# Extra dummy matmuls around the projections and in the second feed-forward's first layer of an eight-core macaron block

## What was changed

Dummy matmuls are added at six places, and the order of all other work stays as it is. Behind the first feed-forward 9 stand instead of 4; one follows each half's transposes ahead of the projections; 9 follow the projections. In the second feed-forward alone, 5 dummies of 128 columns stand ahead of the first layer of half 0 and 6 ahead of that of half 1.

```diff
-WARM = (9, 2, 1), 4, (2, 3, 2, 11), 1, 1
+WARM = (9, 2, 1), 9, (2, 3, 2, 11), 1, 1, 9
+START_WARM = 5, 6
...
                 transpose_x(2 * n, 0)
                 if n:
+                    keep_warm(START_WARM[0], P)
                     layer1(n, 0)
                     transpose_x(2 * n, 1)
+                    keep_warm(START_WARM[1], P)
                 else:
...
             feed_forward(0)
             keep_warm(WARM[1])
 
-            for a in range(2):
-                transpose_x(1, a)
+            transpose_x(1, 0)
+            keep_warm(1)
+            transpose_x(1, 1)
+            keep_warm(1)
             pe.wait_ge(s("large_in"), 16)
...
             projection(V_BANK, lg("wv"), "v_ready")
+            keep_warm(WARM[5], bank=SCORE_BANK)
 
             def turn(quarter, e, out):
```

## The program it belongs to

```python
x = x + 0.5 * ffn(layernorm(x))
x = x + attn(layernorm(x))
x = x + 0.5 * ffn(layernorm(x))

def attn(x):                       # 16 heads of 8 features, rotary q and k
    q, k, v = split(x @ w_qkv.T)
    q, k = rope(q), rope(k)
    return (softmax(q @ k.T / sqrt(8)) @ v) @ w_out.T

def ffn(x):
    gf = global_net(x.mean(tokens))            # 128 -> 64 -> 32 -> 1
    out = x
    for _ in range(3):
        tf = coupling_net(out)                 # 128 -> 128 -> 64 -> 32 -> 1, per token
        coupling = 0.1 + adaptive_range * (0.7 * gf + 0.3 * tf - 0.5) * 2
        out = out + coupling * twist(out)
    return out
```

## The kernel as it stood

| | before |
|---|---|
| median of 3 executions | 129.57 us (126.58 to 129.66) |
| profiled execution, its own time | 126.58 us |
| its span, slowest core (core 6) | 124.8 us |
| spans of cores 0 to 7 | 121.1, 121.9, 121.5, 121.7, 122.3, 120.8, 124.8, 121.2 us |
| mean granted TensorE clock of core 6; of core 7 | 0.926; 0.943 |
| busy on core 6: PE, DVE, ACT, POOL | 103.7, 77.8, 76.3, 36.9 us |
| chain that ended last: PE, DVE, ACT, POOL | 56%, 20%, 12%, 4% |

### Its profile

One profiled execution on the slowest core, in us unless ns is written; L12 is line 12 of the kernel. 1 busy time (PEld: TensorE's weight loads), 2 busy tenths in 40 slices (PEclk: granted clock), 3 DMA queues, 4 the chain that ended last, 5 costly groups with the idle time before them and its releaser, 6 DMA issues.

```text
span 124.8 us, 1902 instructions; the slowest of 8 cores (120.8 to 124.8 us)
## 1 busy us (share of the span) xinstructions
PE 103.7 (83%) x677; PEld 49.0 (39%) x677; DVE 77.8 (62%) x194; ACT 76.3 (61%) x163; POOL 36.9 (30%) x69
## 2 busy tenths in 40 slices
PE   6789899559399567989988897989979959998890
PEld 2146466239244223323212222224315526774660
DVE  0662864955749999968899988814202751067642
ACT  4055456621986569999878888888738034224460
POOL 8950889520692300000000000000000270066780
PEclk9999999995959999999999999999999995558997
DMA  3830000000000000000000000000000000000002
GB/s 86 183 92 0 0 5 0 3 0 0 0 3 0 0 0 5 0 0 0 5 0 0 0 0 0 5 0 0 0 0 0 0 3 5 0 3 0 0 0 84
DMA packets 1017, 1.50 MB, mean 12 GB/s; under 512 B 112, under 2 KB 752, under 8 KB 1008
## 3 DMA queue, kind: packets, MB, share of 16 engines
q1 hardware_dynamic: 720, 0.88, 2.9%
q10 hardware_dynamic: 288, 0.51, 1.7%
HBM read 1.13 MB, written 0.26 MB: 11 GB/s over the span
## 4 chain that ended last, share of the span: by engine, by line
PE 56%; DVE 20%; ACT 12%; POOL 4%; issue 3%; DMA 2%; DVEq 0%; POOLq 0%; ACTq 0%
PE ps L920 13%; PE ps L908 10%; DVE nmax L503 8%; ACT probs L686 6%; PE ps L738 5%; PE ps L715 3%; PE ps L751 3%; PE ps L745 3%; PE ps L880 3%; DMA x<-x 2%; PE ps L934 2%; PE ps L731 2%; PE ps L725 2%; DVE stats L354 2%; PE ps L756 2%
## 5 line engine op out<-in xcount | busy, mean ns | idle before, releaser
L503 DVE TENSOR_REDUCE nmax<-ps 128x2 f32<-128x1024 f32 x32 | 37.7, 1218 | 4.7 <-PE ps L880 4.7
L686 ACT ACTIVATE probs<-ps 128x512 f32<-128x512 f32 x64 | 34.9, 609 | 6.8 <-PE ps L908 6.5
L715 PE MATMUL ps<-warm 128*128 128x128 bf16 (+1 forms) x109 | 20.8, 301 | 1.5 <-POOL warm L273 1.1
L908 PE MATMUL ps<-qmst,kst 64*128 64x512 bf16 x64 | 19.7, 383 | 2.7 <-ACT probs L686 0.9
L278 POOL TENSOR_TENSOR rstd<-var,minus_half 128x2 f32<-128x2 f32 x6 | 4.2, 708 | 60.0 <-DVE var L363 59.9
L920 PE MATMUL ps<-probs,vst 128*32 128x512 f32 x128 | 17.0, 605 | 1.3 <-ACT probs L686 1.3
L880 PE MATMUL ps<-kst,qst 64*128 64x512 bf16 x64 | 16.1, 395 | 2.2 <-DVE nmax L503 2.2
L908 PEld LDWEIGHTS ps<-qmst,kst 64*128 64x128 bf16 x64 | 5.0, 93 | 22.6 <-ACT probs L686 16.3
L715 PEld LDWEIGHTS ps<-warm 128*128 128x128 bf16 x109 | 9.5, 110 | 9.8 <-issue 5.7
L388 DVE TENSOR_TENSOR zb<-ps,smalls 128x128 f32<-128x128 f32 x8 | 2.3, 290 | 11.0 <-PE ps L738 10.9
L561 ACT ACTIVATE xT<-ps 128x256 f32<-128x256 f32 x6 | 2.3, 382 | 10.8 <-PE ps L720 10.8
(11 more groups left out here) (98 smaller groups left out, 160.5 us busy)
## 6 DMA issues: line engine op xcount, KB each, us to landing
smalls<-small ACTq DMA_DIRECT2D x1, 369.0 KB, 5.5
larges<-large SPq DMA_DIRECT2D x1, 280.0 KB, 2.8
out<-x SPq DMA_DIRECT2D x2, 128.0 KB, 1.7
smalls<-small SPq DMA_DIRECT2D x1, 196.0 KB, 5.3
x<-x ACTq DMA_DIRECT2D x1, 128.0 KB, 3.0
x<-x SPq DMA_DIRECT2D x1, 128.0 KB, 2.8
```

Of the source, the lines that this page charges most:

```text
L503: nc.vector.tensor_reduce(nmax[:, p, lt], ps[:, bank:bank + 2, :], AX_X, ALU.max, negate=True).then_inc(s("s_used"), 1)
L686: nc.scalar.activation(probs[:, of % SLOTS, S * mt:S * mt + S], ps[:, bank, :], ACT.Exp, scale=SCALE)\
L715: nc.tensor.matmul(ps[:, bank, 0:columns], warm[:, 0:P], warm[:, 0:columns], start=True, stop=True)
L908: last = nc.tensor.matmul(ps[:, bank, :], kst[rows, pair, P * mt:P * mt + P], qmst[rows, pair, :], start=True, stop=True)
```

## Forecast, written ahead of the run

TensorE at half clock was taken to bound the stretches changed. First half saves 1.3 us, second feed-forward 4.0 on core 6; slowest core 121.0, plus 1.8 device time is 122.8, likeliest 123.3 with some clock loss, range 121.3 to 127.0 us.

## On the chip

Faster: a run takes 1.8% less time than it did.

| | before | after |
|---|---|---|
| median of 12 executions | 128.97 us (124.94 to 130.13) | 123.49 us (122.62 to 124.39) |
| ratio, 95% interval | | 0.982 (0.974 to 0.991) |
| profiled execution, its own time | 126.58 us | 123.02 us |
| its span, slowest core | 124.8 us (core 6) | 121.2 us (core 7) |
| spans of the other seven cores | 120.8 to 122.3 us | 119.6 to 120.2 us |

The ratio shows a smaller gain than the step between the medians (123.49 / 128.97 = 0.958), because it leaves out every execution over 1.5% above the fastest of its kernel, which for the kernel before are nine of the twelve.

A forecast was written before the change was run, and what follows sets the result against it.

The forecast's parts named there:

- The time, 123.3 us forecast: Whole kernel: likeliest time 123.3 us, range 121.3 to 127.0; faster by over 2% 0.63, within 2% 0.31, slower 0.06.
- 121.0 us plus 0.5: Slowest core after: another than core 6, 122.3 less 1.3, or 121.0 us; some core still losing its clock makes 123.3 likeliest.
- The first half: Projections, first turns and first scores: dummies hold the clock and save 1.3 us in sum on every core.
- the forecast 0.8: Projections: at full clock the 4.26 us take about half; only the first third gates the rotary step, gaining about 0.8 us.
- held the projections back by 0.1: Ahead of the projections: the dummy behind the second transposes may take back 0.1 us of the gain.
- The turns and first scores: Behind the projections: a second turn like the first saves 0.4 us (1.03 against 0.63), the first scores about 0.2 more.
- no dummy would end too late: The nine behind the projections last 1.9 us and end before the turns' data is ready; the 11 short ones fit the gaps.
- The feared case: Projections still lose the clock, the nine delay turns by up to 1.9 us, second feed-forward loses it again: 128.5 us.
- make that loss rarer: Second feed-forward: 11 short dummies at about 0.05 us each fit the gaps and make core 6's 4.0 us loss rarer.
- The sum from the profile: Slowest core's span: core 6 falls from 124.8 to about 119.5, leaving another core slowest at 121.0 us.

## Review

### Why the prediction was right about the time and wrong about the size of the change

**The main cause.** The kernel before lost its time to the slowest of eight cores. TensorE idles 0.57 and 0.71 us ahead of the two first layers of the second feed-forward; on some cores the clock then falls from 2.4 to 1.2 GHz, and the stretch from the first layer to the second turn of the state takes 12.43 us instead of 8.45. The eleven short dummies in those gaps alone took the kernel from 129.79 to 124.60 us. With everything else of the change and without them it took 125.85 us, and two of eight cores of its profiled execution showed the 4 us loss again. Four kernels here hold all eleven (the kernel after, the short dummies alone, and the kernel after without the nine dummies behind the projections or without those ahead of them): in their 24 executions no core took over 123.1 us, and in the kernel after none over 122.2. The two parts of the change overlap: the short dummies alone brought 5.2 us, everything else alone 3.9, both together 6.3 (129.79 to 123.49).

**The time, 123.3 us forecast and 123.49 measured, was right, in part by luck.** The slowest core was forecast at 121.0 us plus 0.5 for a core that still loses its clock somewhere, and is 121.2 us in the profiled execution. But the 121.0 came from core 4, at 122.3 us before, less 1.3. Core 4 had run at half clock from 46 to 53 us, in the middle stage, and after it didn't and took 119.7 us. Other cores lost their clock there instead, core 7 above all, which the forecast hadn't named.

**The first half, forecast as 1.3 us on every core, was right only in sum.** The mean start of the output projection over the eight cores moved from 97.0 to 95.6 us, by 1.4. Of this the first row maximum had gained 0.9 (36.7 to 35.8 us, means). From the start of the projections to the rotary step the mean fell by 0.7 us (1.98 to 1.24), near the forecast 0.8; as the dummy behind the second transposes held the projections back by 0.1, as forecast, and the transposes themselves began 0.05 later, the rotary step gained 0.55 (29.41 to 28.86 us). The turns and first scores gave 0.3 us in the mean where 0.6 was forecast: the 0.4 of the second turn of q and k was read on core 6, and core 7 of the same execution already took 0.62 us for it. The other 0.5 us were not forecast: in the middle stage, at 44 to 53 us, six of eight cores fell to half clock for 3.4 to 6.8 us before and three of eight after.

**That no dummy would end too late was right.** Behind the projections they leave 1.12 us idle ahead of the first turns. The feared case, dummies behind slow projections that hold up the turns, was seen only with the dummies ahead of the projections taken away, on one core, at 0.2 us against the feared 1.9. Two readings were off and changed nothing: the nine dummies took 2.10 us and not 1.9, and the three idle pieces ahead of the two first layers add up to 1.55 us (0.28, 0.56 and 0.71) and not 1.8.

**The step that failed is the one from the profiled execution to the size of the change.** The prediction said that the fillers "make that loss rarer", took 4.0 us off one core that happened to be the slowest, and put the result, 123.3, beside a median of 129.57. That is 4.8% off; the medians moved by 4.2%, but the ratio, 0.982, stands for 1.8%. The sum from the profile was 3.8 us (124.8 to 121.0) on a time of 126.58; 123.49 / 0.982 makes the time before that the ratio uses about 125.7 us, so that it saw 2.2 us. The term that was mis-sized for it is the loss in the second feed-forward: 4.0 us on the profiled core, while the first half and the middle stage took 1.4 of the 2.2 us and leave 0.8 for it. The fastest execution of before, 124.94 us, can hardly hold a loss of 4 us: it took about what the kernel takes with the short dummies alone (124.07 to 124.89 us). How its cores stood isn't known, so this part is argued and not shown.

The prediction also never asked what lay between 126.58 and 129.57. In six further executions of the kernel before, run beside the experiments, the slowest core stood at 124.7 to 128.3 us, five different cores in all, with mean clocks from 0.926 down to 0.852. There the gain was not 2% but 4%: a ratio of 0.963 with the short dummies alone. How much the change brings thus depends on how many cores lose the clock and for how long, and a single execution with one such core says little about it. No trace here shows a core at 128 us. One core took 127.3 us, at a mean clock of 0.891, with the short dummies left out. An estimate from these two numbers is 2 x (1 - 0.891) x 127.3 = 28 us at half clock, which would be about the whole second feed-forward (101.8 to 127.3 us) instead of ten; that it fell there, and not in part in the middle stage, isn't shown.

**The clock itself.** In every trace here the granted clock was 1.0 or 0.5, and ahead of the last microseconds it fell behind idle time of TensorE and came back under work: on core 6 of the kernel before it fell at 27.7 us, behind idle time of 2.22 and 0.34 us, and came back at 31.1 us within the projections. The Trainium skill, "TensorE: Matmul & The Clock Gate", section "What's actually happening", describes just that: the slow clock is the default and activity releases it; by that rule, the traces agree. The same section warns that the number of slow matmuls varies between runs of one kernel. Here it was the fall that varied, and from core to core: of two cores of one execution with the same 1.48 us of work in 2.87 us, one lost the clock and the other kept it.

### What to carry to other kernels

Where a kernel's time is that of the slowest core, look at the spans and the granted clock of every core and of several executions before pricing a change: here a clock that one core in eight lost in the profile was lost, by the spans, in nearly every execution by some core. Short gaps between dependent matmuls (here 0.3 to 0.7 us each) can be enough to lose it for 10 us, and dummies narrower than the gap cost nothing as long as they end before the data is ready. Size them from the gap at full clock, and check the trace at half clock too, since there they take longer: one of 512 columns 0.61 us in place of 0.38 here.

### What the runs showed of the hardware

A loss costs very different amounts depending on where it falls. In the second feed-forward, 10 us at half clock cost 4.0 us. In the middle stage 7 us cost 1.5. After, core 2 and core 7 begin the exponentials' matmuls at 42.46 and 42.50 us; core 2 keeps the clock:

```profile
44.66 0.39 PE L886 MATMUL ps<-kst,qst 64*128 64x512 bf16 x2 [0.61 <-DVE nmax L504]
44.98 0.62 PE L868 MATMUL ps<-ident_bf,tok 128*128 128x128 bf16 x8
```

and core 7 loses it in the same gap:

```profile
44.71 0.61 PE L886 MATMUL ps<-kst,qst 64*128 64x512 bf16 x2 [0.62 <-DVE nmax L504]
45.25 1.04 PE L868 MATMUL ps<-ident_bf,tok 128*128 128x128 bf16 x8
```

It then runs at half clock for 7 us and reaches the output projection at 96.81 us, core 2 at 95.23: 1.5 us more than the 0.04 us between them at the start. The slower matmuls first fill idle time: core 2 still idles 0.64 us ahead of 46.24 us, where core 7 doesn't idle at all. That stretch is now what separates the slowest core (121.2 us) from the fastest (119.6 us), and the change puts no dummy there.
